# A DLRM tower on one core: the looked-up values in two float32r parts instead of three bfloat16 parts

### What does this kernel compute?

```python
e = jnp.stack([tbl_0[ids[:, 0]], ..., tbl_25[ids[:, 25]]], axis=1)        # 512 samples x 26 x 128, f32
combined = jnp.concatenate([dense[:, None, :], e], axis=1)                # 27 vectors of 128 a sample
inter = jnp.einsum('bfd,bgd->bfg', combined, combined)                    # 27 x 27 dot products a sample
z = jnp.concatenate([dense, inter[:, iu, ju]], axis=1)                    # upper triangle, 351 values
h = jnp.concatenate([z, dense], axis=1)
h = jnp.maximum(h @ W_top1 + b_top1, 0.0)                                 # 607 -> 512
h = jnp.maximum(h @ W_top2 + b_top2, 0.0)                                 # 512 -> 256
y = h @ W_top3                                                            # 256 -> 1
```

### What does the change do?

The table is split in two float32r parts: ScalarE copies the f32 table into a float32r tile (`high`), VectorE subtracts `high` from the table into another float32r tile (`low`). Each table then has 16 matmuls of 512 columns, with float32r weights and a float32r one-hot matrix. VectorE compares the int32 ids directly; ScalarE's cast of the ids to f16 is gone. The tables have three buffers instead of four, the one-hot matrices two instead of three, and a table's buffer is free once its `low` is made instead of once its lookup is done. ScalarE copies a lookup's result before it rounds the table after next; VectorE subtracts before it compares.

```diff
--- before.py
+++ after.py
@@ -31,8 +31,7 @@
 from concourse import mybir
 
 F32 = mybir.dt.float32
-BF16 = mybir.dt.bfloat16
-F16 = mybir.dt.float16
+F32R = mybir.dt.float32r
 I32 = mybir.dt.int32
 U32 = mybir.dt.uint32
 ALU = mybir.AluOpType
@@ -47,8 +46,9 @@
 BANKS = 2
 WARM = 13
 BANK = 512
-TABLES = 4
-HOTS = 3
+TABLES = 3
+HOTS = 2
+SPLITS = 3
 COLS = 28
 SHIFTS = 14
 CHUNKS = 3
@@ -91,11 +91,10 @@
         pairs = sb("pairs", [PAIRS, 2, CHUNKS, P])
         identity = sb("identity", [P, P])
         table = sb("table", [VP, TABLES, VC, D])
-        rest = sb("rest", [VP, TABLES, VC * D])
-        low = sb("low", [VP, TABLES, VC * D], BF16)
-        onehot = sb("onehot", [VP, HOTS, VC, TILES * P], BF16)
+        high = sb("high", [VP, SPLITS, VC * D], F32R)
+        low = sb("low", [VP, SPLITS, VC * D], F32R)
+        onehot = sb("onehot", [VP, HOTS, VC, TILES * P], F32R)
         ids_wide = sb("ids_wide", [P, 2, TILES * P], I32)
-        ids16 = sb("ids16", [P, 2, TILES * P], F16)
         row_index = sb("row_index", [VP, VC], I32)
         row_number = sb("row_number", [VP, VC])
         w1d = sb("w1d", [P, 2, N1])
@@ -108,9 +107,7 @@
         y = sb("y", [1, B])
         b1, b2, w3 = vec[:, 0:C1], vec[:, C1:C1 + C2], vec[:, C1 + C2:C1 + 2 * C2]
         y_tiles = y[:, :].rearrange("o (p t) -> o t p", t=TILES)
-        table_halves = table[:, :, :, :].rearrange("v j c d -> v j (c d)").bitcast(BF16)
         table_words = table[:, :, :, :].rearrange("v j c d -> v j (c d)")
-        rest_halves = rest[:, :, :].bitcast(BF16)
 
 
 
@@ -135,9 +132,8 @@
         row_index_ready = sem("row_index_ready")
         row_number_ready = sem("row_number_ready")
         wide_landed = [sem(f"wide_landed{j}") for j in range(RESIDENT)]
-        ids16_ready = sem("ids16_ready")
         onehot_ready = sem("onehot_ready")
-        rest_ready = sem("rest_ready")
+        high_ready = sem("high_ready")
         low_ready = sem("low_ready")
         found = sem("found")
         found_copied = sem("found_copied")
@@ -185,10 +181,10 @@
             sp.dma_start(ids_sb[:], ids.rearrange("(p t) f -> p t f", t=TILES)).then_inc(ids_landed, 16)
             for j in range(RESIDENT):
                 if j >= 2:
-                    sp.wait_ge(ids16_ready, j - 1)
+                    sp.wait_ge(onehot_ready, VC * (j - 1))
                 sp.dma_start(ids_wide[:, j % 2], small_ids[j:j + 1, :].to_broadcast([P, TILES * P])).then_inc(wide_landed[j], 16)
                 if j >= TABLES:
-                    sp.wait_ge(found, j - TABLES + 1)
+                    sp.wait_ge(low_ready, j - TABLES + 1)
 
 
                 rows_of = small[j].rearrange("(p c) d -> p c d", c=VC)
@@ -243,18 +239,14 @@
 
                 if j >= 2:
                     pe.wait_ge(found_copied, j - 1)
-                pe.wait_ge(table_landed[j], 32)
+                pe.wait_ge(high_ready, j + 1)
                 for c in range(VC):
                     pe.wait_ge(onehot_ready, VC * j + c + 1)
-                    pe.matmul(found_ps[j % 2], table_halves[:, j % TABLES, 2 * c * D + 1:2 * (c + 1) * D:2],
+                    pe.matmul(found_ps[j % 2], high[:, j % SPLITS, c * D:(c + 1) * D],
                               onehot[:, j % HOTS, c, :], start=(c == 0), stop=False)
-                pe.wait_ge(rest_ready, j + 1)
-                for c in range(VC):
-                    pe.matmul(found_ps[j % 2], rest_halves[:, j % TABLES, 2 * c * D + 1:2 * (c + 1) * D:2],
-                              onehot[:, j % HOTS, c, :], start=False, stop=False)
                 pe.wait_ge(low_ready, j + 1)
                 for c in range(VC):
-                    last = pe.matmul(found_ps[j % 2], low[:, j % TABLES, c * D:(c + 1) * D],
+                    last = pe.matmul(found_ps[j % 2], low[:, j % SPLITS, c * D:(c + 1) * D],
                                      onehot[:, j % HOTS, c, :], start=False, stop=(c == VC - 1))
                 last.then_inc(found, 1)
 
@@ -431,27 +423,28 @@
                 act.wait_ge(pairs_turned, t + 1)
                 act.copy(pairs[:, t % 2].rearrange("a c b -> a (c b)"), pairs_ps).then_inc(pairs_copied, 1)
 
-            def convert_ids(j):
-                act.wait_ge(wide_landed[j], 16)
-                if j >= 2:
-                    act.wait_ge(onehot_ready, VC * (j - 1))
-                act.copy(ids16[:, j % 2, :], ids_wide[:, j % 2, :]).then_inc(ids16_ready, 1)
+            def round_table(j):
+
+                act.wait_ge(table_landed[j], 32)
+                if j >= SPLITS:
+                    act.wait_ge(found, j - SPLITS + 1)
+                act.copy(high[:, j % SPLITS], table_words[:, j % TABLES]).then_inc(high_ready, 1)
 
             def copy_found(j):
 
                 act.wait_ge(found, j + 1)
                 act.copy(cols[:, :, :, j].rearrange("d t b -> d (t b)"), found_ps[j % 2]).then_inc(found_copied, 1)
 
-            convert_ids(0)
-            convert_ids(1)
+            round_table(0)
+            round_table(1)
             for j in range(RESIDENT):
                 if j == 1:
                     copy_dense()
                 for t, k in beside_lookup(j):
                     copy_group(act, act.copy, t, k)
+                copy_found(j)
                 if j + 2 < RESIDENT:
-                    convert_ids(j + 2)
-                copy_found(j)
+                    round_table(j + 2)
             copy_groups([(1, 3), (1, 4), (2, 0), (2, 1)])
             copy_pairs(0)
             copy_groups([(2, 2)])
@@ -508,24 +501,18 @@
 
             def one_hot(j):
 
-                dve.wait_ge(ids16_ready, j + 1)
+                dve.wait_ge(wide_landed[j], 16)
                 if j >= HOTS:
                     dve.wait_ge(found, j - HOTS + 1)
                 for c in range(VC):
-                    dve.tensor_scalar(onehot[:, j % HOTS, c, :], ids16[0:VP, j % 2, :], row_number[:, c:c + 1],
+                    dve.tensor_scalar(onehot[:, j % HOTS, c, :], ids_wide[0:VP, j % 2, :], row_number[:, c:c + 1],
                                       None, ALU.is_equal).then_inc(onehot_ready, 1)
 
-            def subtract_upper(j):
-
-
-                b = j % TABLES
-                dve.wait_ge(table_landed[j], 32)
-                if j >= TABLES:
-                    dve.wait_ge(found, j - TABLES + 1)
-                dve.tensor_tensor(rest[0:VP, b], table_words[:, b], table_halves[:, b, 1::2],
-                                  ALU.subtract).then_inc(rest_ready, 1)
-                dve.wait_ge(rest_ready, j + 1)
-                dve.tensor_tensor(low[:, b], rest[0:VP, b], rest_halves[:, b, 1::2],
+            def subtract_high(j):
+
+
+                dve.wait_ge(high_ready, j + 1)
+                dve.tensor_tensor(low[:, j % SPLITS], table_words[:, j % TABLES], high[:, j % SPLITS],
                                   ALU.subtract).then_inc(low_ready, 1)
 
             dve.memset(cols[:, 0, :, F:SLOTS], 0.0)
@@ -534,11 +521,11 @@
             dve.tensor_copy(row_number[:], row_index[:]).then_inc(row_number_ready, 1)
             dve.wait_ge(row_number_ready, 1)
             one_hot(0)
-            subtract_upper(0)
+            subtract_high(0)
             for j in range(RESIDENT):
                 if j + 1 < RESIDENT:
+                    subtract_high(j + 1)
                     one_hot(j + 1)
-                    subtract_upper(j + 1)
             for t in range(2, TILES):
                 last = dve.memset(cols[:, t, :, F:SLOTS], 0.0)
             last.then_inc(cols_zeroed, 1)
```

### What does the profiler show before the change?

How to read it: one execution, slowest core, us unless ns; L and a number is a source line. 1 busy time by engine, 2 the same in 40 slices (tenths; PEclk the granted TensorE clock), 3 DMA queues, 4 the chain that set the end, 5 groups by cost and what they waited for, 6 DMA issues and landing times.

```text
span 120.0 us, 3513 instructions
## 1 busy us (share of the span) xinstructions
PE 104.5 (87%) x1558; PEld 72.2 (60%) x1558; DVE 66.8 (56%) x126; ACT 34.4 (29%) x51; POOL 66.0 (55%) x75
## 2 busy tenths in 40 slices
PE   4968999999999999999698759999999996416993
PEld 4933545454545545454287649988987975415990
DVE  4089999999999999950034604911354223070022
ACT  4111566270707172433310312401241241001200
POOL 2777776777767777677777677776740000000000
PEclk9999999999999999999999999999999999995589
DMA  1799999999797999212122222221220000000000
GB/s 53 244 260 297 260 260 261 257 261 230 193 238 199 274 250 252 75 44 59 51 49 71 49 57 57 49 66 49 62 53 0 5 0 0 5 0 5 3 0 1
DMA packets 5736, 13.80 MB, mean 115 GB/s; under 512 B 1845, under 2 KB 1845, under 8 KB 5721
## 3 DMA queue, kind: packets, MB, share of 16 engines
q1 hardware_dynamic: 3544, 9.11, 28.8%
q0 software_dynamic: 2176, 4.46, 15.1%
HBM read 13.57 MB, written 0.00 MB: 113 GB/s over the span
## 4 chain that ended last, share of the span: by engine, by line
PE 75%; DVE 12%; issue 6%; DMA 4%; ACT 1%; SPq 0%; DVEq 0%
PE gram L253 13%; PE gram L257 13%; PE layer_ps L287 12%; PE gram L249 12%; PE gram L271 11%; PE layer_ps L318 6%; PE turned L238 5%; DVE grams L500 5%; DMA ids_wide<-small_ids 4%; DVE onehot L515 2%; PE layer_ps L281 2%; PE layer_ps L327 2%; DVE cols L402 2%; DVE rest L525 1%; DVE h L486 1%
## 5 line engine op out<-in xcount | busy, mean ns | idle before, releaser
L219 POOL DMA_INDIRECT rows<-table,ids_sb x68 | 65.2, 959 | 21.8 <-issue 20.4
L515 DVE TENSOR_SCALAR onehot<-ids,row_number 125x512 bf16<-125x512 f16 x72 | 23.3, 392 | 4.1 <-ACT ids L438 4.1
L271 PE MATMUL gram<-cols 128*32 128x28 f32 x1024 | 13.4, 196 | 6.8 <-issue 4.8
L249 PE MATMUL gram<-onehot,table 125*128 125x512 bf16 x72 | 17.0, 379 | 1.0 <-DMA table<-table 1.0
L402 ACT COPY cols<-turned 128x512 f32<-128x512 f32 (+1 forms) x14 | 13.1, 950 | 15.0 <-PE turned L238 15.0
L253 PE MATMUL gram<-onehot,rest 125*128 125x512 bf16 x72 | 17.0, 379 | 0.3 <-DVE rest L525 0.3
L257 PE MATMUL gram<-onehot,low 125*128 125x512 bf16 x72 | 17.0, 379 | 0.0
L271 PEld LDWEIGHTS gram<-cols 128*32 128x32 f32 x1024 | 11.2, 109 | 9.7 <-issue 7.9
L443 ACT COPY cols<-gram 128x512 f32<-128x512 f32 x9 | 9.6, 1064 | 24.2 <-PE gram L257 24.2
L287 PE MATMUL layer_ps<-pairs,w1p 126*128 126x128 f32 x96 | 14.6, 316 | 0.9 <-ACT pairs L432 0.9
L402 DVE COPY cols<-turned 128x512 f32<-128x512 f32 (+1 forms) x6 | 5.6, 939 | 16.9 <-PE turned L238 16.9
(11 more groups left out here) (33 smaller groups left out, 55.2 us busy)
## 6 DMA issues: line engine op xcount, KB each, us to landing
table<-table SPq DMA_DIRECT2D x9, 448.0 KB
ids_wide<-small_ids SPq DMA_DIRECT2D x9, 256.0 KB, 7.0
rows<-table,ids_sb POOLq DMA_INDIRECT x68, 6.1
w1p<-w_pairs SPq DMA_DIRECT2D x1, 756.0 KB
w1d<-w_dense SPq DMA_DIRECT2D x1, 512.0 KB, 7.1
w2s<-w SPq DMA_DIRECT2D x1, 512.0 KB, 11.5
table<-table SPq DMA_DIRECT2D x9, 52.0 KB
dense_sb<-dense SPq DMA_DIRECT2D x1, 256.0 KB, 7.7
```

Source lines behind the costliest of these rows:

```text
L219: pool.indirect_dma_start(rows[:, t, n, :], None, tables[n], bass.IndirectOffsetOnAxis(ap=ids_sb[:, t, f - 1:f].bitcast(U32), axis=0)).the ...
L249: pe.matmul(found_ps[j % 2], table_halves[:, j % TABLES, 2 * c * D + 1:2 * (c + 1) * D:2], onehot[:, j % HOTS, c, :], start=(c == 0), stop ...
L271: last = pe.matmul(gram_rows[Q * k:Q * (k + 1), q, 0:G], one, one[:, 0:G], start=True, stop=True)
L515: dve.tensor_scalar(onehot[:, j % HOTS, c, :], ids16[0:VP, j % 2, :], row_number[:, c:c + 1], None, ALU.is_equal).then_inc(onehot_ready, 1)
```

### What were the times without the change?

| what | value |
|---|---|
| time, median of 3 executions | 122.92 us (122.47 to 124.51) |
| profiled execution: own time, span | 121.84 us, 120.0 us |
| TensorE matmuls busy | 104.5 us (87%) |
| VectorE busy | 66.8 us (56%) |
| GpSimd busy | 66.0 us (55%) |
| ScalarE busy | 34.4 us (29%) |
| 12 to 24 us: TensorE, VectorE busy of 12.00 | 12.00, 11.93 us |
| 12 to 24 us: DMA share, rate | 1.04, 260 GB/s |
| 36 to 48 us: DMA share, rate | 0.92, 244 GB/s |
| 48 to 60 us: DMA share, rate | 0.21, 57 GB/s |
| granted TensorE clock, 0 to 100 us; 100 to 120 us | 1.00; 0.83 |

### What happened to the run time?

The changed kernel took 125.6 us, median of 4 executions (125.08 to 126.56), against 122.81 us before (122.47 to 124.51). The profiled execution took 125.77 us with a span of 124.0 us, against 121.84 and 120.0 us before.

A forecast was written before the change was run, and what follows sets the result against it. TensorE was taken to set the pace during the lookups, with VectorE nearly as full; gathers and table loads limit the gain. Sum: 122.9 - 9.0 (lookups end earlier) + 0.5 (clock falls earlier) = 114.4 us, range 109.5 to 128 us.

The forecast's parts named there:

- A lookup of 3.90 us: TensorE's lookup with one group of eight matmuls fewer: 0.44 + 2 x 1.73 = 3.90 us instead of 5.63 us.
- The strongest case named for the other side: TensorE's float32r columns take two cycles: lookup 7.4 us, kernel about 138 us; no own chance, slower overall 0.30.
- 4-byte compares at the old pace: VectorE's compares stay at 0.33 us each, so a table needs 8 x 0.33 + 1.26 = 3.9 us.
- The smaller case named for the other side: VectorE's 4-byte compares at half the pace: about 6 us a table, time near 127 us; no own chance given.
- The step that failed: GpSimd's gathers beside and behind the lookups: 29th issued near 38 us, last issued at 87.7 us, as before.
- The landing: The 29th gather, needed by the last group beside the lookups, was to land near 44 us.
- The lookups' end near 49 us: TensorE's lookups end near 49 us instead of 58.6, 9 us earlier, held by the 29th gather and table loads.
- A tail that can come about 9 us forward: Work behind the lookups moves about 9 us forward: last gathers land near 90 us, their transposes ran at 99.3 us.
- the predicted gain: Whole kernel: lookups' end 9.0 us earlier, less 0.5 us for the clock, taking 122.9 to 114.4 us.

### Why was the prediction wrong?

The prediction was 114.4 us and faster; measured were 125.6 us and slower by about 2.5% (ratio 1.0164 to 1.0327).

The main cause: with VectorE's compares on 4-byte ids in SBUF the gathers that GpSimd issues take longer, and the gathers became the chain that sets the end. A gather beside such a compare waits for it; a gather that starts inside a subtraction, which reads two tiles in SBUF, or is held up into one, ends 0.8 to 0.9 us after the subtraction's end. With f16 ids the compares had waited for the gathers (0.47 instead of 0.26 us from start to start), and the gathers had missed nearly all subtractions. In the changed kernel the 68 gathers took 76.0 us instead of 65.2 us, and the 51st was issued at 77.04 instead of 66.42 us and landed at 80.21 us, where TensorE waited for it with 43.6 us of the span still to come. The kernel before with nothing changed but the ids from f16 to f32 took 130.2 us instead of 122.5 us, with gathers of 81.3 us. A second limit lay close by: the order of the loads held the end of the lookups at 60.2 us.

Point by point:

- A lookup of 3.90 us, if a float32r column costs what a bfloat16 column does. The mechanism was right. Eight float32r matmuls of 512 columns took 1.93 us from start to start where TensorE was fed, against 1.73 us for bfloat16, a tenth more. A float32r weight load takes 188 ns at the full clock instead of 98 ns, not much less than the matmul of 0.24 us that covers it. The strongest case named for the other side, two cycles a column and a time of 138 us, did not come.
- 4-byte compares at the old pace, 0.33 us. They were slower: 0.40 us from start to start. The 0.33 us was read as the pace of the compare, but it is a mean of 0.26 us undisturbed and 0.47 us where a gather held it up, and in this the contention could have been seen beforehand. With the subtraction the new pace makes 4.5 us a table instead of the predicted 3.9 us, still under the 5.63 us of before. The smaller case named for the other side, compares at half the pace, was put at about 6 us a table; by its own terms it is 8 x 0.66 + 1.26 = 6.5 us, and it did not come either.
- The step that failed: the gathers were taken to keep their issue times, the 29th near 38 us, the last at 87.7 us. The prediction priced the compare only on the engine that runs it. In the changed kernel 27 gathers, all but one beside compares or two-source instructions, took 1.03 to 2.42 us instead of 0.94 us, the 29th began at 47.2 us and the last at 98.3 us. The landing was mis-sized too: in the kernel before, the 29th gather was issued at 38.4 us and landed 9.0 us later, at 47.4 us, not near 44 us. With the ids read from PSUM they took 68.8 us together, with the same one-hot writes; with 56 of 72 compares left out, and with them the loop described next, 69.1 us, and the kernel took 120.3 us, less than before.
- The lookups' end near 49 us. It was 60.2 us, and until then TensorE had waited for one-hot matrices (5.2 us) and for no gathered group. The order of the loads made a loop: compare, load of the wide ids and the table behind it (6.1 us), round (1.05 us), subtract (1.23 us), compare (3.25 us), 12 us for two tables. The prediction had looked at load bandwidth and not at what releases a load. ScalarE's cast of the ids had freed their buffer early; without it the buffer is held until VectorE has compared. This was a limit, but not the only one: with the table's load put ahead of the ids' load the kernel took 124.6 to 128.5 us. In one of its slower executions the last one-hot matrix was ready 7.3 us earlier, TensorE waited up to 7.24 us for a gathered group instead, and the lookups ended at 62.1 us.
- A tail that can come about 9 us forward. This was too much even with undisturbed gathers. It looked only at the last gather, landed near 90 us. But each group has its own deadline, and the tightest is the 51st gather: at its old issue time of 66.42 us and a landing 3.17 us later, with 43.7 us behind it, the span ends at 113.3 us, a time of 115.1 us with the 1.8 us between span and time. That is already above the 114.4 us forecast.

How the shift of 4.0 us in the span divides: the lookups ended 1.65 us later, and between their end and layer 2 of the first tile TensorE needed 20.2 us instead of 17.8 us, as it followed the gathers. The first part is the loop's in this kernel, as TensorE waited for one-hot matrices and for no gathered group up to then; the second is the gathers'. An estimate: had the gathered groups been there in time behind the lookups, the span would be 60.25 + 17.8 + 43.6 = 121.7 us, still above the 120.0 us of before. So neither limit alone explains why the predicted gain is missing, and no run frees the gathers and keeps the loop. What the runs show is that removing the loop alone brings no visible gain, and removing most compares together with the loop brings 1.8% over the kernel before.

### What carries over to other kernels?

When a change alters the type or memory of a VectorE operand, look at GpSimd's queue as well: an off-path engine with 10 us of slack became the path here because its 68 gathers took 10.8 us longer beside another engine's instructions. A spread in the durations of one instruction (332 to 552 ns here) is worth a look before the mean is used: it can show who is already waiting for whom. Before counting a gain on one engine, list for each later consumer the issue time of what it waits for (here each gathered group, not the last one alone), and add how much work stands behind it. And when a conversion is dropped, ask which buffer it had been freeing early, and which loads stand behind that buffer in the queue.

### What did the runs show of the hardware?

- A gather issued by GpSimd took 0.94 us undisturbed. Beside VectorE's compares of 125 x 512 from a 4-byte source in SBUF most took 1.18 to 1.28 us, one 2.07 us. One that started inside a subtraction with both sources in SBUF, or was held up into one, ended 0.8 to 0.9 us after its end, so up to 2.42 us in all; one held up over a subtraction and eight compares took 4.79 us. Wholly under compares from PSUM, or from f16 in SBUF, gathers kept their 0.94 us.
- The same compare took from start to start 0.26 us with f16 ids, 0.47 us where a gather ended in it, 0.40 us with 4-byte ids in SBUF whether it wrote bf16 or float32r, and 0.66 us with f32 ids in PSUM.
- Float32r matmuls of 512 columns ran at 0.24 us each, one instruction a matmul, bfloat16 at 0.22 us; their weight loads took 188 ns and 98 ns, all at a granted clock of 1.00.
- In the changed kernel the granted clock averaged 0.86 of 2.4 GHz from 24 to 48 us, where TensorE had gaps of up to 2.2 us between lookups, and 1.00 in the kernel before, where it had none. In the kernel before with f32 ids it averaged 0.83 from 48 to 60 us, behind a wait of 4.4 us.
